# A perceiver kernel: the first cross-attention's last tile and the causal attention's first tile laid into each other

**Profile.** The page is one execution under the profiler, slowest core; times in us unless marked ns, Lnnn a source line. Parts: engine busy times, 40 slices in busy tenths (PEclk is TensorE's granted clock), DMA queues, the critical chain, the costliest instruction groups (busy, mean ns, idle before and its releaser), DMA issues.

```text
span 1355.9 us, 30159 instructions
## 1 busy us (share of the span) xinstructions
PE 1236.7 (91%) x12492; PEld 828.3 (61%) x12492; DVE 813.9 (60%) x1826; ACT 659.8 (49%) x1111; POOL 155.4 (11%) x181
## 2 busy tenths in 40 slices
PE   5996997899999999999999999999996799549997
PEld 2665676465656667666666666666665466426664
DVE  2443786556567677777767777776774488731111
ACT  2331233244256666766666666666773455212222
POOL 0000000000010100101001010100101122132222
PEclk9997998899999999999999999999998899759999
DMA  8677000100091000000000000000000655232220
GB/s 303 256 294 240 0 2 0 49 0 0 9 291 38 26 2 26 26 26 26 26 2 26 26 26 26 26 12 16 2 2 17 192 198 179 67 101 37 44 42 13
DMA packets 47039, 91.36 MB, mean 67 GB/s; under 512 B 7490, under 2 KB 38594, under 8 KB 43588
## 3 DMA queue, kind: packets, MB, share of 16 engines
q1 hardware_dynamic: 41572, 84.63, 19.0%
q0 software_dynamic: 4080, 4.22, 1.9%
q10 hardware_dynamic: 1264, 0.72, 0.2%
HBM read 70.19 MB, written 20.28 MB: 67 GB/s over the span
## 4 chain that ended last, share of the span: by engine, by line
PE 63%; issue 25%; DVE 4%; ACT 3%; DMA 2%; POOL 1%; SPq 1%; POOLq 0%; ACTq 0%; DVEq 0%
PE psA L1897 10%; PE psS L1884 8%; PE psC L1911 7%; PE psD L1845 6%; PE psS L2192 6%; PE psD L1852 6%; PE psB L1897 4%; PE psB L1839 2%; PE psC L2210 1%; PE psB L2210 1%; DMA rel_scratch<-relbuf 1%; ACT arena L831 1%; PE psD L1605 1%; SPq L390 1%; POOL moe_slots L626 1%
## 5 line engine op out<-in xcount | busy, mean ns | idle before, releaser
L1262 DVE TENSOR_SCALAR_CACHE_REDUCE arena<-psS 128x1604 f32<-128x1604 f32 x128 | 234.1, 1829 | 160.3 <-PE psS L1884 160.3
L824 ACT ACTIVATE arena<-arena,least 128x1604 f32<-128x1604 f32 x128 | 209.0, 1633 | 29.2 <-DVE arena L1262 29.2
L1897 PEld LDWEIGHTS psA<-ident,arena 128*128 128x128 f32 x1024 | 114.6, 141 | 98.2 <-issue 68.6
L1897 PE MATMUL psA<-ident,arena 128*128 128x128 f32 x1024 | 162.7, 281 | 6.6 <-ACT arena L831 5.8
L831 ACT ACTIVATE arena<-psA 128x512 f32<-128x512 f32 x128 | 76.5, 597 | 108.4 <-PE psA L1897 108.4
L1884 PE MATMUL psS<-relbuf,region 32*128 32x400 f32 (+1 forms) x1024 | 122.2, 546 | 0.6 <-ACT relbuf L812 0.6
L1911 PE MATMUL psC<-arena 128*32 128x128 f32 (+1 forms) x3328 | 115.5, 275 | 1.0 <-DVE cT L1286 1.0
L1897 PE MATMUL psB<-ident,arena 128*128 128x128 f32 (+1 forms) x640 | 112.7, 274 | 0.0
L1845 PE MATMUL psD<-region,x_wk 128*32 128x401 f32 x984 | 105.5, 500 | 0.8 <-DVE arena L1256 0.7
L818 ACT ACTIVATE relbuf<-psD,x_k 128x401 f32<-128x401 f32 x120 | 71.5, 596 | 66.9 <-PE psD L1845 66.9
L1852 PE MATMUL psD<-x_wv,region 128*128 128x256 f32 (+1 forms) x390 | 101.5, 380 | 0.0
(11 more groups left out here) (366 smaller groups left out, 1947.7 us busy)
## 6 DMA issues: line engine op xcount, KB each, us to landing
arena<-in_ctx SPq DMA_DIRECT2D x8, 1664.0 KB, 6.9
arena<-in_ctxT SPq DMA_DIRECT2D x8, 1601.0 KB, 10.1
arena<-in_L_ffn_w SPq DMA_DIRECT2D x8, 1536.0 KB, 6.4
region<-in_ctxT SPq DMA_DIRECT2D x16, 600.0 KB, 4.1
moe_slots<-region SPq DMA_DIRECT2D x1, 9159.0 KB, 34.8
rel_scratch<-relbuf SPq DMA_DIRECT2D x18, 256.0 KB, 2.0
relbuf<-rel_scratch SPq DMA_DIRECT2D x64, 64.0 KB, 1.9
region<-in_ctxT SPq DMA_DIRECT2D x16, 200.5 KB, 2.5
```

The lines of the kernel that those rows point to most:

```text
L824: act.activation(p4[p % 2], p4[p % 2], ACT.Exp, bias=least4[:, p % 2:p % 2 + 1], scale=-1.0, accum_out=total4[:, j, p:p + 1]).then_inc(sem ...
L1262: ts(p4[p % 2].rearrange("p (r k) -> p r k", r=QTR), psS[:, :].rearrange("p (r k) -> p r k", r=QTR)[:, :, 0:WQ], -1.0, None, ALU.mult, ALU ...
L1897: ins = pe.transpose((psA, psB)[g % 2][0:KEYS4[k], i_ * P:(i_ + 1) * P], p4[p % 2][:, k * P:k * P + KEYS4[k]], ident[:])
```

**Starting point.**

| what | value |
|---|---|
| time, median of 3 | 1352.61 us (1352.15 to 1359.14) |
| the profiled execution | 1357.71 us, span 1355.9 us |
| TensorE (PE) busy | 1236.7 us, 91% of the span |
| VectorE (DVE) busy | 813.9 us, 60% |
| ScalarE (ACT) busy | 659.8 us, 49% |
| GpSimd (POOL) busy | 155.4 us, 11% |
| mean granted TensorE clock | 0.96 |

**Reference program.**

```
x = x + cross_attention(layernorm(x), ctx, ctx)     # one head; softmax(q k^T) v, no output projection
x = x + causal_attention(layernorm(x), ...)         # 16 heads of 16, half of each rotary, one null key; softmax, @ wo
x = x + expert_ffn(layernorm(x), ...)               # 8 experts, top 2, and 2 shared
...                                                 # second layer: cross-attention, attention with
                                                    # relative positions, experts with tokens routed in two groups
```

**Change tried.** Tile 0's layer norm for a2 (VectorE) moves in behind the scaling of x1's tile 6, and its turn (TensorE) and copies (ScalarE) ahead of x1's last weighted sum. Tile 0's projections follow that sum at once. The last x1 tile's turn, output projection and residual add are taken out of the loop's helper and written behind the projections; their turn goes to `psD` instead of `psB`. Tile 1's norm moves ahead of the rotary part of tile 0. GpSimd clears a2's value blocks once the last x1 scores are done, not once x1 is done, and computes tile 0's root before that.

```
# GpSimd
-            pool.wait_ge(sem("x1_done"), TILES)
+            root(N2)
+            pool.wait_ge(sem("x1_scores"), TILES)
...
-            with pool.Fori(0, TILES) as t:
+            with pool.Fori(1, TILES) as t:
                 root(t + N2)
# ScalarE
-            for s in range(2):
-                tile(TILES // 2 - 1, s, 1 - s)
+            tile(TILES // 2 - 1, 0, 1)
+            act.wait_ge(sem("ld_const"), 7 * 16)
+            act.activation(ident_r[:], ident[:], ACT.Copy)
+            act.activation(causal_r[:], causal[:], ACT.Copy).then_inc(sem("a2_mask"), 1)
+            copy_norm(N2, twice=True, ps=psD[:, D:2 * D])
+            act.wait_ge(sem("x1_oT_ps"), TILES)
+            act.activation(oT[:, 0, :], psD[:, 0:P], ACT.Copy).then_inc(sem("x1_oT"), 1)
...
-            act.wait_ge(sem("ld_const"), 7 * 16)
-            act.activation(ident_r[:], ident[:], ACT.Copy)
-            act.activation(causal_r[:], causal[:], ACT.Copy).then_inc(sem("a2_mask"), 1)
             act.wait_ge(sem("g_set"), 2)
-            copy_norm(N2, twice=True, ps=psD[:, D:2 * D])
             values(0, first=True)
# VectorE
                 ts(onat[:, 0:P], psC[:, 0:P], rsum[:, s:s + 1], None, ALU.mult).then_inc(sem("x1_on"), 1)
+                if left == 1:
+                    norm(0, N2)
                 if left > 0:
                     turned(t + 1, 1)
...
-            for s in range(2):
-                tile(TILES // 2 - 1, s, 1 - s)
-            dve.wait_ge(sem("x1_done"), TILES)
+            tile(TILES // 2 - 1, 0, 1)
+            ch(dve.reciprocal(rsum[:, 1:2], sums[:, 1:2]))
+            dve.wait_ge(sem("x1_o"), TILES)
+            ts(onat[:, 0:P], psC[:, 0:P], rsum[:, 1:2], None, ALU.mult).then_inc(sem("x1_on"), 1)
...
-            norm(0, N2)
-            queries_keys(0)
             dve.wait_ge(sem("xnT_ps"), N2 + 1)
             norm(1, N2 + 1)
+            queries_keys(0)
+            dve.wait_ge(sem("x1_y"), TILES)
+            tt(xt(TILES - 1), xt(TILES - 1), psC[:, D:2 * D], ALU.add).then_inc(sem("x1_done"), 1)
# TensorE (the last sum of a tile is now a helper of its own, weighted(i, s))
-            for s in range(2):
-                tile(TILES // 2 - 1, s, 1 - s)
+            tile(TILES // 2 - 1, 0, 1)
+            turn_norm(N2, psD[:, D:2 * D])
+            weighted(TILES // 2 - 1, 1)
...
             pe.wait_ge(sem("ld_w2"), 8 * 16)
-            turn_norm(N2, psD[:, D:2 * D])
             projected(0)
+            pe.wait_ge(sem("x1_on"), TILES)
+            pe.transpose(psD[:, 0:P], onat[:, 0:P], ident[:]).then_inc(sem("x1_oT_ps"), 1)
             values_of(psS[:, 0:512], a2_wv, 0).then_inc(sem("a2_v"), 1)
+            pe.wait_ge(sem("x1_oT"), TILES)
+            mm(psC[:, D:2 * D], oT[:, 0, :], x1_wv, start=True, stop=True).then_inc(sem("x1_y"), 1)
             turn_norm(N2 + 1, psD[:, D:2 * D])
             pe.wait_ge(sem("a2_mask"), 1)
             mask(0)
             content(0)
+            pe.wait_ge(sem("x1_done"), TILES)
```

More of the change, by code:

```diff
@@ L1648, in turned, with weighted @@
                     ins.then_inc(sem("x1_pT"), 1)
-            def tile(i, s, left):
+            def weighted(i, s):
                 t = i * 2 + s
[L1652 to L1655, removed]
                 pe.wait_ge(sem("x1_ptA"), t * 2 + 2)
@@ L1663, in tile @@
                 ins.then_inc(sem("x1_o"), 1)
+            def tile(i, s, left):
+                t = i * 2 + s
+                if left > 0:
+                    scores(*after(i, s, 1), t + 2 if left > 1 else None)
+                if left > 1:
+                    queries(t + 2)
+                weighted(i, s)
                 if left > 1:
```

**Predicted.** TensorE sets the kernel's pace (busy 91%), but this seam is a chain of single steps: 0.4 + 3.8 + 5.3 + 4.5 = 14.0 us for 27.05, 0.5 allowed for handovers, so 12.5 us go; likeliest 1340 us, range 1337 to 1344.

**Effect.** Run time went down by 0.82%.

Nine runs of each kernel on one chip: 1344.03 us median with the change (1341.42 to 1347.53), 1354.74 us before (1349.83 to 1361.52). The ratio is 0.9918, 95% interval 0.9904 to 0.9931: 11.1 us less, interval 9.3 to 13.0 (1354.74 times the distance of the ratio from 1).

What follows compares the result with a forecast made beforehand.

Steps and rivals of the forecast that it cites:

- The main cause: Between last weighted sum and causal loop: tile 0's norm and turn go ahead of the sum, projections start when it ends.
- The order on VectorE: Ahead of tile 0's scores: they waited for the second tile's norm and turn; now 4.5 us of scores follow key blocks.
- The deferred tail: Last cross tile's turn, output projection and residual add: fit under VectorE's rotary and key blocks; no size of their own.
- The projections' full speed: Tile 0's projections: no TensorE gap before them, so 3.82 us like tile 1's, instead of 6.6 and more.
- The size of the stretch after: Last weighted sum to the causal loop's first projection: a chain of 14.0 us for 27.05, plus 0.5 us for handovers.
- 0.4 us of delay from the norm laid into tile 6: Cross-attention's tile 6: tile 0's norm laid in there lengthens the chain by about 0.4 us.
- The scores: Last step before the causal loop's first projection: 4.5 us, taken from the earlier trace (134.22 to 138.69).
- 0.5 us allowed for handovers: Same stretch: allowance on top of the 14.0 us chain, leaving 12.5 us saved.
- the rest of the kernel just moves forward: Everything behind the stretch: only shifts earlier, so the whole 12.5 us arrives.
- The way to the other side: Late causal weights, or tile 6's longer chain and low clock, later phases waiting for weights: 1352 us; slower 0.01.

**Why the prediction was right, and where it was off.**

The forecast was 1340 us, 12.5 us under the kernel before, counted from 1352.61 us, the median of its first three runs. Measured were 11.1 us less (ratio 0.9918, interval 0.9904 to 0.9931; medians of nine runs 1344.03 and 1354.74 us); from 1352.61 us that ratio gives 1341.5. Direction and mechanism held: the main cause of the gain is tile 0's norm and turn, moved ahead of the last weighted sum. Two steps were off, in opposite directions, and that they nearly cancel is luck.

- **The main cause held.** The forecast said that the stretch between the last weighted sum of the cross-attention and the causal attention's loop is a chain of handovers that TensorE waits out, and that tile 0's norm, turn and copies laid under that sum take the largest part off it. The stretch went from 27.05 to 13.01 us in the traces. With tile 0's norm and turn alone put back behind the sum it is 19.93 us, 6.9 of the 14.0 us are gone again, and the time falls by 5.7 us against the kernel before (interval 3.4 to 7.9) instead of 11.1. Two kernels with the last cross tile's tail in its old place and the same order on VectorE, without and with the norm and turn laid in, have 23.10 and 13.32 us, and timed gains of 2.6 and 12.3 us.
- **The order on VectorE held.** The second tile's norm ahead of the first tile's rotary part was to free the scores. Put alone into the kernel before, it shortens the stretch by 3.95 us, of which 3.2 are the wait in front of the scores and the rest is clock (timed 2.6 us, interval from 0 to 5.1 less).
- **The deferred tail is small.** With the last cross tile's turn and output projection ahead of the projections again, these start 1.8 us later, and the time (12.3 us under the kernel before, interval 8.5 to 16.3) can't be told from that of the whole change. That is so because the norm is laid in. With the norm and turn put back behind the sum, the projections start 4.3 us behind it instead of 7.2, so there the tail out of the way is worth 2.8 us.
- **The projections' full speed held.** The forecast had the projections at full speed, 3.8 us, because nothing idles ahead of them; they took 3.88, at a granted clock of 1.00 (2.4 GHz), where they had taken 6.82 at a granted 0.54. With products that nobody reads in the idle time of the kernel before, its projections ran at full speed too, and the stretch lost 3.3 us: the clock is a quarter of the gain, not the whole. That quarter is read from traces; the timed change of that kernel is 0.8 us less, interval from 3.1 less to 1.6 more. The 6.82 us behind the wait agree with the Trainium skill, page "TensorE: Matmul & The Clock Gate", section "HAM oscillation — how this bites in real kernels": there a wait in front of each block of products costs the wait and then the half rate as well. Not every wait here did so, as the last section shows.
- **The size of the stretch after was off by a little.** 0.4 us of delay from the norm laid into tile 6 did not come: the last weighted sum starts at 108.46 us, before at 108.58, the norm lying in VectorE's free time. The scores were put in at 4.5 us, their half-clock time; they took 3.81, and 2.3 in three other kernels in which the clock stayed full. With the 0.5 us allowed for handovers, 14.5 us were forecast and 13.01 are in the trace.
- **The step that failed is "the rest of the kernel just moves forward".** Of the 14.0 us won in that stretch, 11.7 reach the second layer. The rest is lost where the causal attention ends and the expert stage begins: the same code takes 41.57 us before and 43.91 after, since TensorE's granted clock stays at half from 216 to 237 us, where the kernel before had the full clock back in between; TensorE's waits there are the same in both traces, from 0.47 to 4.28 us. With the idle time there filled by products that nobody reads, the clock stays at 1.00, this part takes 36.8 us, and the kernel runs 18.7 us under the kernel before (interval 13.1 to 24.4; an estimated 4.8 us of it the kernel before could save there too, 41.57 to 36.8; it was not run). The forecast had 1.5 us too little in the first stretch and was silent on the 2.3 us behind it.
- **The way to the other side did not come.** The loads were to bring weights late. In the trace of the kernel after, TensorE waits only once between the weighted sum and the loop's first projection, 2.47 us on VectorE's key blocks, and no load ends a wait of it there or where the expert stage begins.

In six other kernels too the lead at the start of the second layer (from 2.3 to 20.8 us, counted from the start of the trace) lies inside the interval of the timed difference. Counted from the weighted sum it does so in five; with the gap of the kernel before filled it is 3.4 us, where the interval ends at 3.1. What stays open: each trace is one execution, so whether the change always gives these 2.3 us back, or only in some executions, isn't shown.

**What to carry to other kernels.**

At the border of two stages, look for the first operations of the next stage that depend on nothing in the last tile, and put them in front of that tile's last long block on the engine that sets the pace; here putting back the norm and turn alone cost 6.9 of the 14 us, lost clock included, while deferring the last tile's tail on top of that brought under 2. Read the order on the helping engines too: the second tile's norm, whose turn TensorE makes ahead of the first tile's scores, stood behind the first tile's key blocks, and the scores came 3.2 us late. Before counting a saving in full, look at the next place where TensorE waits: the same code there costs more or less by where the clock falls.

**What the runs showed of the hardware.**

- Behind a wait of TensorE of 2.5 to 3 us, in front of the same scores, the granted clock fell to 0.50 in three executions and stayed at 1.00 in two. It fell behind 2.47 us in the kernel after (at 121.5 us, the scores took 3.00 us), behind 2.47 us with tile 0's norm and turn put back (3.54 us) and behind 3.02 us in the kernel before with VectorE's order alone changed (3.12 us). It stayed behind 3.01 us with the tail ahead of the projections, and behind 2.47 us in the kernel whose only difference from after lies at the end of the causal attention: there the scores took 1.94 us, and the stretch from the weighted sum to the loop 11.54 us instead of 13.01. The length of the wait alone doesn't tell which it will be. In those two it was the second tile's step that grew, 13.86 and 13.83 us, where the step is 12.19 us at full clock.
- Half clock outlasts the wait ahead of it: in after, TensorE was busy all the time from 122 to 128 us at a granted 0.50.
- From the start of the second layer (its first query projection) to the end of the span, where all eight kernels run the same instructions, the traces have 974.1 to 980.4 us (978.7 before, 974.1 after). This spread of 6.3 us from one execution to another is more than half of the gain. The two profiled spans lie 16.3 us apart because 4.6 us of it add to the 11.7.
